# Rotary halves exchanged on ScalarE, exponentials per head, and a written-out routing stage in a cross-attention and mixture-of-experts kernel

### What does this kernel compute?

```python
# block 1, called with layernorm(x) as q, ctx_2048 as kv (64 rows a batch); H=16, HD=128, R=64, LOOKBACK=8
kv_c, q_c = kv @ W_kvc, q @ W_dq
q_nope = heads(q_c @ W_uq); q_rope = rope(heads(q_c @ W_qr))     # rope: (x1*cos - x2*sin, x1*sin + x2*cos)
k_nope = heads(kv_c @ W_uk); k_rope = rope(kv_c @ W_kr); v = heads(kv_c @ W_uv)
scores = (q_nope . k_nope + q_rope . k_rope) / sqrt(HD + R)
attn = softmax(where(good, scores, -1e30))
x = x + (attn . v) @ W_o
# block 4, h = layernorm(x), flattened to 1024 tokens
scores = softmax(h @ gate_w.T); topk_w, topk_i = top_k(scores, 6)
pos = rank of each (token, choice) within its expert; valid = pos < 32
y = combine(expert_swiglu(dispatch(h)), topk_w * valid)
shared = (silu(h @ sw_gate) * (h @ sw_up)) @ sw_down              # 352 inner channels
out = x + y + shared
```

### Which lines change?

Rotary: PE makes each product once, with the columns of the weight rearranged so that the two halves of a pair of heads lie on partitions 0 to 63 and 64 to 127; ACT copies each PSUM bank with the halves exchanged and one negated (`swap`), and DVE multiplies the bank with cosine, the copy with sine, and adds. All of `rotary` now stands ahead of the transposes of the probabilities, and the turn of the next batch behind both tiles' scores. Softmax: the scale is folded into the weights, DVE writes the negated maximum, and ACT makes 16 exponentials of 128x64 a tile straight from PSUM with that maximum as bias; ACT's two copies for the next batch stand between them, and DVE's subtraction is gone. Routing: the loop is written out; the shared expert's second product goes in three chunks of 128, 128 and 96 rows where it had four of 88; logits stand behind positions and the transposes; the last batch makes no turn, logits and scores for a batch that does not exist, and its positions, slot table and ordering stand ahead of the rest of its shared expert.

```diff
-            half = wqr.rearrange("p r a (h i n) -> p r a h i n", h=2, i=2)
-            for h in range(2):
-                po.tensor_scalar(half[:, :, 1, h, 0, :], half[:, :, 0, h, 1, :], -1.0, 1.0, ALU.mult, ALU.mult).then_inc(on("wqr2"), 1)
-                po.tensor_copy(half[:, :, 1, h, 1, :], half[:, :, 0, h, 0, :]).then_inc(on("wqr2"), 1)
+            for i in range(2):
+                po.tensor_copy(wqr[:, :, 1, :].rearrange("p r (i h n) -> p r i h n", i=2, h=2)[:, :, i],
+                               wqr[:, :, 0, :].rearrange("p r (h i n) -> p r h i n", i=2, h=2)[:, :, :, i]).then_inc(on("wqr2"), 1)
...
             def rotary(b, first, last):
 
                 pe.wait_ge(on("a_qc"), b + 1)
-                for r in range(first, last):
-                    if r >= 4:
-                        pe.wait_ge(on("a_rope"), b * (H // 2) + (r - 3))
+                for k in range(first, last):
                     for i in range(2):
-                        ins = mm(bank(r % 4)[:, i * S:(i + 1) * S], wqr[:, r, i, :], qcT, start=True, stop=True)
+                        ins = mm(bank(k)[:, i * S:(i + 1) * S], wqr[:, 2 * k + i, 1, :], qcT, start=True, stop=True)
                     ins.then_inc(on("a_qp"), 1)
...
             def attend(b, ahead):
-                pe.wait_ge(on("a_rot"), b * (H // 2) + (H // 2))
+                pe.wait_ge(on("a_rot"), b * 4 + 4)
                 for t in range(TB):
                     for h8 in range(2):
                         if t == 0 and h8 == 1:
@@ -697,9 +698,8 @@
                             ins = mm(o[:, i * P:(i + 1) * P], qcs[:, 4 * h8 + i, t * P:(t + 1) * P],
                                      KR[:, ds(b, 1), :].squeeze(1), start=False, stop=(i == 3), skip_group_check=True)
                     ins.then_inc(on("a_sp"), 1)
-                    if ahead and t == 0:
-                        turn("a", b + 1, 0, xnb)
                 if ahead:
+                    turn("a", b + 1, 0, xnb)
                     latent(b + 1)
                     rotary(b + 1, 0, 4)
                 else:
@@ -707,9 +707,7 @@
                 for t in range(TB):
                     turn_probs(b, t)
                 outputs(b, 0)
-                if ahead:
-                    rotary(b + 1, 4, H // 2)
-                elif stop >= "B":
+                if not ahead and stop >= "B":
                     pe.wait_ge(on("wT_ev"), 2 * KD)
                     turn_tokens(0, 2)
                 outputs(b, 1)
@@ -718,12 +716,12 @@
             through(0, 1)
             latent(0)
             through(1, 2)
-            pe.wait_ge(on("wqr2"), 4)
-            rotary(0, 0, 4)
+            pe.wait_ge(on("wqr2"), 2)
+            rotary(0, 0, 2)
             through(2, 4)
-            rotary(0, 4, 6)
+            rotary(0, 2, 3)
             through(4, 6)
-            rotary(0, 6, 8)
+            rotary(0, 3, 4)
             through(6, 4 * B)
             pe.wait_ge(on("w_ev"), LAST_JOB)
...
-                turn("d", 0, 6, xnb)
-                logits(0)
-                with pe.Fori(0, B) as b:
-
-                    for t, outs in enumerate(((bank(4), bank(5)), (bank(7), PS[:, ds(b * 512, 512)]))):
-                        if t:
-                            pe.wait_ge(on("d_kept"), b + 1)
-                        for a in range(2):
-                            for k in range(KD):
-                                ins = mm(outs[a][:, 0:IS], xT[:, k, t * P:(t + 1) * P], sgu[:, a, k, :],
-                                         start=(k == 0), stop=(k == KD - 1))
-                        ins.then_inc(on("d_sgp"), 1)
-
-                    pe.wait_ge(on("d_sub"), b + 1)
-                    turn("d", b + 1, 6, xnb)
-                    logits(b + 1)
+                def shared_in(b, t):
+                    if t:
+                        pe.wait_ge(on("d_kept"), b + 1)
+                    gate = bank(4) if t == 0 else bank(7) if b < B - 1 else bank(6)
+                    for a, o in enumerate((gate, bank(b) if t and b < B - 1 else bank(5))):
+                        for k in range(KD):
+                            ins = mm(o[:, 0:IS], xT[:, k, t * P:(t + 1) * P], sgu[:, a, k, :],
+                                     start=(k == 0), stop=(k == KD - 1))
+                    ins.then_inc(on("d_sgp"), 1)
+
+                def positions(b):
 
                     pe.wait_ge(on("d_sel"), b * TB + TB)
-                    pe.wait_ge(on("d_ssg"), b * TB + TB)
                     pe.wait_ge(on("d_acc"), b + 1)
                     for t in range(TB):
                         mm(bank(7)[:, t * E:(t + 1) * E], beforeb[:, :], selb[:, t, :], start=True, stop=False)
@@ -865,18 +857,21 @@
                             mm(bank(7)[:, t * E:(t + 1) * E], onesb[:, :], selb[:, 0, :], start=False, stop=False)
                         ins = mm(bank(7)[:, t * E:(t + 1) * E], onesb[:, :], earlier[:, :], start=False, stop=True)
                     ins.then_inc(on("d_posp"), 1)
-                    for t in range(TB):
-                        pe.wait_ge(on("d_sh"), b * TB + (t + 1))
-                        for j in range(JS):
-                            ins = pe.transpose(bank(4 + t)[0:CE, j * P:(j + 1) * P], sh[:, t, j * CE:(j + 1) * CE], ident)
-                        ins.then_inc(on("d_shTp"), 1)
-
-                    for t in range(TB):
-                        pe.wait_ge(on("d_shT"), b * TB + (t + 1))
-                        for j in range(JS):
-                            ins = mm(PS[:, ds(b * 512 + t * D, D)], shT[:, t, j, :], sdn[:, j, :],
-                                     start=(j == 0 and t == 0), stop=False, skip_group_check=True)
-                        ins.then_inc(on("d_shd"), 1)
+
+                def shared_turn(b, t):
+                    pe.wait_ge(on("d_sh"), b * TB + (t + 1))
+                    for j, (lo, hi) in enumerate(SC):
+                        ins = pe.transpose(bank(4 + t)[0:hi - lo, j * P:(j + 1) * P], sh[:, t, lo:hi], ident)
+                    ins.then_inc(on("d_shTp"), 1)
+
+                def shared_out(b, t):
+                    pe.wait_ge(on("d_shT"), b * TB + (t + 1))
+                    for j, (lo, hi) in enumerate(SC):
+                        ins = mm(bank(b)[:, t * D:(t + 1) * D], shT[0:hi - lo, t, j, :], sdn[0:hi - lo, j, :],
+                                 start=(j == 0 and t == 0), stop=False, skip_group_check=True)
+                    ins.then_inc(on("d_shd"), 1)
+
+                def slot_info(b):
                     pe.wait_ge(on("d_D"), b + 1)
                     pe.wait_ge(on("d_rt"), b + 1)
                     for g in range(NG):
@@ -885,6 +880,38 @@
                                      Rt[:, t, g, :], start=(t == 0), stop=(t == TB - 1))
                     ins.then_inc(on("d_info"), 1)
 
+                turn("d", 0, 6, xnb)
+                logits(0)
+                for b in range(B - 1):
+                    for t in range(TB):
+                        shared_in(b, t)
+                    pe.wait_ge(on("d_sub"), b + 1)
+                    turn("d", b + 1, 6, xnb)
+                    pe.wait_ge(on("d_ssg"), b * TB + TB)
+                    positions(b)
+                    for t in range(TB):
+                        shared_turn(b, t)
+                    logits(b + 1)
+                    for t in range(TB):
+                        shared_out(b, t)
+                    slot_info(b)
+
+                last = B - 1
+                shared_in(last, 0)
+                pe.wait_ge(on("d_kept"), B)
+                positions(last)
+                pe.wait_ge(on("d_sub"), B)
+                pe.wait_ge(on("d_sh"), last * TB + 1)
+                shared_in(last, 1)
+                slot_info(last)
+                shared_turn(last, 0)
+                pe.wait_ge(on("d_kept"), B + 1)
+                mm(bank(7)[:, 0:NG * RC], regroupb[:, :], kept[:, :, :].rearrange("p g r -> p (g r)"),
+                   start=True, stop=True).then_inc(on("d_order"), 1)
+                shared_out(last, 0)
+                shared_turn(last, 1)
+                shared_out(last, 1)
...
-                pe.wait_ge(on("d_kept"), B + 1)
-                mm(bank(7)[:, 0:NG * RC], regroupb[:, :], kept[:, :, :].rearrange("p g r -> p (g r)"),
-                   start=True, stop=True).then_inc(on("d_order"), 1)
...
 
-            def softmax(b, t):
-                act.wait_ge(on("a_sub"), b * TB + (t + 1))
-                fn(sc[:, t], sc[:, t], ACT.Exp, scale=float(1.0 / np.sqrt(np.float32(HD + R)))).then_inc(on("a_exp"), 1)
+            def swap(b, k):
+
+                act.wait_ge(on("a_qp"), b * 4 + (k + 1))
+                if k >= 2 or not (isinstance(b, int) and b == 0):
+                    act.wait_ge(on("a_rot"), b * 4 + (k - 1))
+                q = bank(k).rearrange("p (i t) -> p i t", i=2)
+                fn(qsw[0:64, k % 2], q[64:128], ACT.Copy, scale=-1.0)
+                cp(qsw[64:128, k % 2], q[0:64]).then_inc(on("a_sw"), 1)
+
```

(143 more changed lines are left out.)

### Where does the old version spend its time?

The page is one execution under the profiler, slowest core; times in us unless marked ns, Lnnn a source line. Parts: engine busy times, 40 slices in busy tenths (PEclk is TensorE's granted clock), DMA queues, the critical chain, the costliest instruction groups (busy, mean ns, idle before and its releaser), DMA issues.

```text
span 445.6 us, 7041 instructions
## 1 busy us (share of the span) xinstructions
PE 363.1 (81%) x2508; PEld 256.8 (58%) x2511; DVE 292.4 (66%) x670; ACT 162.6 (37%) x302; POOL 106.6 (24%) x161
## 2 busy tenths in 40 slices
PE   4689999897998967754457778999959999999686
PEld 2655657776867756432235566766745555665354
DVE  1599977787778684899999775665561444443233
ACT  2464274603312066354544612433323222222130
POOL 2457508693540000000001012122132121111000
PEclk9998999899999988955765555999987999999899
DMA  8995003000000000499960060000002999999942
GB/s 189 300 262 126 14 1 77 1 0 0 0 0 0 2 0 1 128 287 255 252 157 0 1 194 26 24 24 24 0 22 59 332 293 297 274 254 257 258 109 94
DMA packets 43402, 51.17 MB, mean 115 GB/s; under 512 B 6258, under 2 KB 40978, under 8 KB 43154
## 3 DMA queue, kind: packets, MB, share of 16 engines
q1 hardware_dynamic: 41761, 47.17, 41.6%
q0 software_dynamic: 1616, 3.68, 3.3%
HBM read 48.73 MB, written 2.10 MB: 114 GB/s over the span
## 4 chain that ended last, share of the span: by engine, by line
PE 59%; DVE 25%; issue 7%; ACT 3%; DMA 3%; SPq 1%; DVEq 1%
PE PS L892 11%; PE PS L918 5%; PE PS L653 5%; PE PS L851 5%; PE PS L640 4%; PE PS L877 3%; PE PS L612 3%; PE PS L697 2%; PE PS L691 2%; DMA x<-in_x 2%; DVE arena L1333 2%; PE PS L936 2%; PE PS L940 2%; PE PS L780 2%; DVE arena L1454 2%
## 5 line engine op out<-in xcount | busy, mean ns | idle before, releaser
L892 PE MATMUL PS<-arena 128*128 128x256 bf16 x432 | 54.4, 279 | 0.0
L892 PEld LDWEIGHTS PS<-arena 128*128 128x128 bf16 x432 | 43.2, 100 | 5.8 <-issue 0.4
L477 POOL TENSOR_TENSOR rstd<-ve,cst 128x2 f32 x12 | 8.8, 740 | 141.0 <-DVE ve L1201 141.0
L1588 DVE TENSOR_SCALAR arena<-PS,wslot 128x256 f32<-128x256 f32 x16 | 7.7, 483 | 41.9 <-PE PS L940 41.9
L506 POOL DMA_INDIRECT arena<-xn_scratch,toki x17 | 17.5, 1031 | 62.7 <-PE PS L902 54.6
L653 PE MATMUL PS<-arena 128*128 (+1 forms) x128 | 32.4, 411 | 0.0
L640 PE MATMUL PS<-arena 96*128 96x256 f32 x128 | 29.7, 384 | 1.4 <-ACT arena L998 1.4
L653 PEld LDWEIGHTS PS<-arena 128*128 128x128 f32 x128 | 26.5, 211 | 4.1
L958 ACT COPY arena<-PS 128x512 f32<-128x512 f32 (+3 forms) x34 | 18.7, 554 | 26.1 <-PE PS L612 12.9
L640 PEld LDWEIGHTS PS<-arena 96*128 96x128 f32 x128 | 23.8, 190 | 6.8 <-ACT arena L998 2.7
L1285 DVE TENSOR_TENSOR arena<-PS,cst 128x512 f32<-128x512 f32 x32 | 21.7, 687 | 8.1 <-PE PS L640 6.0
(11 more groups left out here) (268 smaller groups left out, 809.3 us busy)
## 6 DMA issues: line engine op xcount, KB each, us to landing
arena<-in_L_ffn_w_gate SPq DMA_DIRECT2D x12, 704.0 KB, 10.8
arena<-in_L_ffn_w_up SPq DMA_DIRECT2D x12, 704.0 KB, 12.4
arena<-in_L_ffn_w_down SPq DMA_DIRECT2D x12, 448.0 KB, 11.7
arena<-in_L_ffn_w_down SPq DMA_DIRECT2D x24, 128.0 KB, 10.3
slot<-in_L_ffn_w_gate SPq DMA_DIRECT2D x4, 704.0 KB, 11.6
slot<-in_L_ffn_w_up SPq DMA_DIRECT2D x4, 704.0 KB, 12.9
arena<-in_L_xattn_W_o SPq DMA_DIRECT2D x1, 2048.0 KB, 17.3
slot<-in_L_ffn_w_down SPq DMA_DIRECT2D x4, 448.0 KB, 12.2
```

The costliest lines, as they stand in the source:

```text
L892: ins = mm(PS[:, n * D:(n + 1) * D], DT[:, u, n * P:(n + 1) * P], ysp[:, u, q, :], start=False, stop=False, skip_group_check=True)
```

### How long did it take before?

| | |
|---|---|
| time, median of 3 runs | 447.25 us (445.5 to 454.2) |
| the profiled execution: its own time, its span | 447.58 us, 445.6 us |
| PE (TensorE matmul) busy | 363.1 us (81%) |
| PEld (TensorE weight load) busy | 256.8 us (58%) |
| DVE (VectorE) busy | 292.4 us (66%) |
| ACT (ScalarE) busy | 162.6 us (37%) |
| POOL (GpSimd) busy | 106.6 us (24%) |
| chain that ended last, by engine | PE 59%, DVE 25%, issue 7%, ACT 3%, DMA 3% |

### What happened to the run time?

Faster: a run takes 5.0% less time than it did.

| | before | changed |
|---|---|---|
| time, median on the same chip | 449.5 us (445.5 to 454.2) | 425.98 us (421.84 to 427.1) |
| ratio changed / before, 95% interval | | 0.9495 (0.9396 to 0.9594) |
| the profiled execution: its time, its span | 447.58 us, 445.6 us | 421.84 us, 419.9 us |

A forecast was written before the change was run, and what follows sets the result against it. PE was taken to carry most of the chain in both stages, with DVE's softmax steps between. Attention's 8 us and routing's 9.5 us made some 17 us saved: 430 us, range 422 to 440 us.

The forecast's parts named there:

- The sum of 17 us: Whole kernel: attention's 8 us and routing's 9.5 us together save some 17 us, giving 430 us.
- 8 us for attention: Attention: 7.5 us saved in three batches, about 2 us paid by the last, about 2.5 us back from the first rotary.
- 9.5 us for routing: Routing: 4.5 us saved in three batches and about 5 us at the first expert group.
- The rotary term: Attention: 3.46 us of rotary products leaves the chain in three batches; net about 2.5 us saved a batch.
- the 1 us that was forecast: Attention softmax: second tile's probabilities about 1 us later than before, not 6, as subtraction goes and scores wait less.
- The step that swaps and rotation fit behind the value products: Attention: ACT's swaps should fit while PE does the value products, with DVE's rotation behind them.
- The price of the small exponentials: Attention, ACT: one 1.06 us exponential becomes sixteen at 0.26 us; 4.2 us a tile, 8.4 us a batch.
- the last attention batch pays about 2 us: End of attention: the last batch has no rotary to lose and pays about 2 us.
- the first rotary gives back 2.5 us: Setup products: the first rotary gives back about 2.5 us.
- The routing loop: Routing batches: second product 3.72 to about 2.8 us, logits' wait filled; 1.5 us a batch, 4.5 us in three.
- The last batch: End of routing: gather 9.3 us after the batch's start, not 14.9; about 5 us saved at the first expert group.
- The slower outcome: Attention: exponentials of 0.37 us or more idle PE, clock drops, 4 to 5 us lost a batch; 453 us; slower chance 0.04.

### Why was the prediction right, and where its terms were off?

**The main cause.** The gain has two parts. Call the time from one batch's second-tile maximum to the next batch's an attention period. Of the 25.7 us between the two profiled executions, 10.4 us fell in the three attention periods and 14.3 us in routing: 5.8 us in its first three batches, 5.6 us from the last batch to the gather, 2.9 us from there to the end of the first expert group. In attention the cause is the rotary products, made once where they were made twice. Before, 3.46 us of them stood on the chain between the two value products of a batch; after, the two value products run as one stretch of 6.91 us. The change without its rotary part needed 83.54 us for three attention periods, against 76.05 us with it and 86.42 us before; the rotary part without the change's other two attention parts (small exponentials, moved turn) needed 79.09 us. In the second and third period, where the granted clock was 1.00 in the first three of these kernels, removing the rotary part gave back 5.4 of 5.8 us. At that clock PE was busy 25.0 to 25.7 us of a period with the products made twice and 21.8 to 22.5 us with them made once, in whichever kernel. Clearest is the third period, in which POOL is all but idle: 24.0 to 24.4 us in all five kernels with the halved products, 27.3, 27.4 and (at a granted clock of 0.94) 28.9 us in all three without. No run parts the halving from the products' new place ahead of the transposes. Put alone into the kernel before, the routing part of the change gave a ratio of 0.967 (0.9545 to 0.9796), some 15 us.

**The time, 430 us with 422 to 440 us.** It ended at 425.98 us, in the range and on its fast side. The sum of 17 us was short of the 22.6 us that the ratio of 0.9495 makes of 448 us. Both of its parts were too small: 8 us for attention, where the stretches up to routing gave 11.0 us, and 9.5 us for routing, where it was 14.3 us. That the time still lies in the range owes as much to its width as to the terms.

**The rotary term held, with a net that was too small.** The prediction took off 3.46 us a batch and kept 2.5 us after costs. The periods fell by 4.5, 2.9 and 2.95 us. The second, at a granted clock of 1.00 before and after, can be accounted for: 3.46 us less between the transposes and the end of the value products; 1.07 us more from the second maximum to the start of that tile's transposes (8.95 us, 96.67 to 105.62, against 7.88 us, 103.01 to 110.89), the 1 us that was forecast; 0.4 us in which PE waits for DVE's rotation; and 0.9 us less from the next scores to the next second maximum (8.18 us against 9.07 us), since they no longer wait for the turn. The forecast had counted this last gain into the later probabilities; it came on top of them. The step that swaps and rotation fit behind the value products held in the third period, where PE goes from value products to scores without a wait; in the second it did not quite, as the chain of the changed kernel runs through DVE's rotation from 105.48 us until the next scores at 114.04 us. In the third, the softmax from the second tile's maximum to the value products took 9.25 us (122.22 to 131.47) where it took 8.99 us before (131.44 to 140.43).

**The price of the small exponentials was mis-sized.** I put one at 0.26 us after the nearest row, a 64x128 copy, and so 4.2 us for the sixteen of a tile. One is 0.21 us, a tile 3.38 us. The Trainium skill, page "ScalarE: Activation LUTs", section "What ACT_TABLE_LOAD costs", gives an ACTIVATE whose bias is a pointer operand 280 ns plus 0.833 ns an element, less 93 ns where they follow each other. As an estimate that is 240 ns for 64 elements; the trace shows less, and it decides.

**The small exponentials brought nothing that could be seen.** With one exponential a tile put back into the changed kernel, three periods took 75.12 us against 76.05 us and the kernel 421.06 us, ratio 0.939 against 0.9495, with overlapping intervals. DVE's subtraction of 1.22 us a tile was traded for 2.3 us more on ACT. Small exponentials and the moved turn (the next batch's transposes, now behind the scores of both tiles) together took 2.9 us off the three periods without the rotary part (86.42 to 83.54 us) and 3.0 us with it (79.09 to 76.05 us). How that divides stays open: putting the turn back cost 0.8 us beside small exponentials and 4.0 us beside whole ones, all of the latter in the first two periods. Of these 4.0 us, 3.0 us are PE's longer busy time at a granted clock of 0.94 where it was 1.00, and no run shows whether the place of the turn brought that clock. Two kernels with the same attention differ by up to 1.6 us in that sum, mainly by the granted clock of one period.

**That the last attention batch pays about 2 us was wrong.** From its second maximum to the table load that ends ACT's part of the stage it took 11.74 us against 11.65 us. The longer exponentials filled time in which ACT had waited before: it was busy 11.72 us of this stretch, against 9.05 us. Up to routing 1.2 us were lost in all, nearly all of it behind that table load, at a granted clock of 0.61 against 0.63; why stays open.

**That the first rotary gives back 2.5 us was too much.** The first scores came 1.4 us earlier (62.32 against 63.68 us). Before, PE's products alone were nearly all of the setup's chain from 38.9 to 62.7 us; after, it runs through the rotation of DVE, and one step of that took 4.15 us (below).

**The routing loop was mis-sized by the copies of ACT.** I counted 1.5 us a batch for a second product in three chunks and a filled wait ahead of the logits; it was 1.6, 2.1 and 2.1 us, 5.8 us in three. The chain of the third batch before holds two copies of ACT with PE waiting for them; that of the changed kernel holds one wait for ACT, since positions and transposes now run while ACT copies the next batch. Before:

```profile
308.14 0.59 ACT xT L993
...
310.52 0.59 ACT arena L1160
```

Changed:

```profile
292.97 0.47 ACT raw L1209
...
293.81 0.78 PE PS L864 x6
294.58 0.84 PE PS L836 x8
```

With the second product's 3.72 us cut to 2.65 us and these, the batch goes from 12.89 to 10.77 us. That is read from the two chains; no run takes the batch apart.

**The last batch held, and a second gain was not foreseen.** The gather was forecast 9.3 us after the batch's start and came after 9.37 us, 5.6 us sooner than before, where about 5 us were forecast. What the prediction lacked is the clock: before, PE was busy 0.66 us of the 4.27 us from the gather to the first expert product, the granted clock there was 0.50 (the 1.2 GHz level) and 0.67 in the first expert group, which took 8.36 us. After, the shared expert's last products fill that wait (2.77 of 3.96 us), the clock stays at 1.00 (2.4 GHz) and the group takes 5.73 us. With the last batch in the order of the others, the gather came 3.0 us later, the wait was empty again (0.66 of 4.17 us) and the group took 7.73 us at a granted clock of 0.73. The Trainium skill, page "TensorE: Matmul & The Clock Gate", section "Part 1: The HAM clock gate", says that an idle PE is held at half its clock until activity releases it. By that rule, which the trace agrees with, the reorder pays twice.

**The slower outcome did not come.** It wanted exponentials of 0.37 us and a PE idle in the softmax; the rate was 0.21 us and the granted clock of the second and third period 1.00. In the first period PE did drop, to 0.68 for the 5.41 us of its rotary products, but before it had dropped there too: value products took 4.45 us at 0.79.

### What carries over to other kernels?

Look for products that only rearrange what another product makes: one copy on an engine with room can replace them, and what they cost is read from whether they stand on the chain. When the end of a stage waits for a gather, order the stage so that indices come first and work that nobody waits for fills the wait: that moved the gather 3 us forward and kept the clock for the first group, 2 us more. A trade of one long instruction for sixteen short ones is worth measuring alone: here it paid nothing.

### What did the runs show of the hardware that was not expected?

A DVE product with both inputs in SBUF stood still while POOL ran products out of SBUF. In the setup of the changed kernel, as the timeline shows it (start us, us):

```profile
46.74 4.15 DVE L1350 TENSOR_TENSOR arena<-arena,cst 128x512 f32<-128x512 f32 x1
...
47.03 3.30 POOL L458 TENSOR_TENSOR slot<-slot 128x704 f32<-128x704 f32 x2
```

The same instruction takes 0.68 us elsewhere; here it took 4.15 us, longer by about the 3.30 us of POOL's two. It is so in all five kernels with the changed rotation. In the three others a 128x256 sum took 3.45 to 3.47 us beside the same two of POOL, where it takes 0.41 us at its shortest. The Trainium skill, page "SBUF — State Buffer", section "SBUF: two separate sides", says that DVE with two SBUF inputs and GpSimd take a shared port as a lock for a whole instruction. The trace agrees, with one thing more: DVE did not get in between POOL's two, although its record begins 0.29 us ahead of theirs.

The last expert groups wait in every kernel. In the chain of the changed kernel:

```profile
386.61 2.75 issue
389.37 1.39 PE PS L941 x16
...
395.10 2.69 issue
```

The profile names no releaser for these waits. The kernel makes PE wait there for the loads of the group's weights, and the DMA engines are busy throughout until about 402 us, so the loads are the likely cause. Such waits came to 5.4 us there and 4.9 to 8.8 us in the other seven kernels. From the start of the second expert group to the fifteenth it is 79.2 to 85.0 us in all eight, whenever the stage began; at 5.73 us a group it would be 74.5 us. An earlier gather is not given back by this, since the loads for later groups start when the first groups end (issued at 317.99, 323.72 and 329.45 us, each within 0.1 us of the end of a group); but differences of 2 to 3 us between kernels drown in it, so stretches of the trace, and not totals, had to tell the parts apart.
